# Latent attention: the context's values projected for all batches in packed tiles of 128 rows, in the stage before

## Chip, cores and metric

The kernel runs on the 8 cores of one Trainium2 chip. Each core works on 8 of the 64 batches and nothing passes between cores. The time is that of the slowest core, in device microseconds: 778.33 us, the median of 3 runs (777.1 to 778.45).

## The reference

Eight layers follow one another, attention and feed-forward in turn. All but the last pair keep x of 128 tokens by 128 features per batch; the context has 77 rows of 128 features per batch. The change concerns the last attention layer (L3, "latent attention"), in which the normalised context and the normalised x are both keys and values:

```python
x = _layernorm(features, gm, bm)          # features: the context, 77 rows
lat = _layernorm(latents, gl, bl)         # latents: x after six layers, 128 rows
q = (lat @ Wq)
kv_input = jnp.concatenate([x, lat], axis=1)
k = (kv_input @ Wk)
v = (kv_input @ Wv)                       # 16 heads of 64
...
out = jnp.einsum('bhqf,bhfd->bhqd', alphas, v)
return out @ Wo
```

The context's part of v depends on the input and on weights alone. The layer ahead of it (L2's feed-forward) is a mixture of 16 routed and 2 shared experts with a router that takes 4 of 16. All arithmetic of the products is float32.

## The kernel before

Eight phases run in order, each a loop over the 8 batches of the core: 0 attention, 1 experts, 2 attention, 3 experts, 4 tanh attention, 5 mixture, 6 (latent) attention, 7 quantised feed-forward. Each phase is written as a list of "heads" (its beginning) and "steps". `order_of_steps` puts them into one list, and each engine emits its own instructions in that order; so an engine runs strictly in program order, and semaphores join the engines. All but the last few heads of a phase (two for phase 5, seven for phase 6) are laid between the last steps of the phase before. Phase 7 has no steps of its own until the end: it is a guest in the gaps of phase 6's steps, beginning two batches later, and its VectorE chain for one batch is spread over some seven steps.

**Phase 5, `mixture`.** Four steps per batch. TensorE: `turn_x` transposes the normalised x (L1363), `route` makes the logits (L1367), `product_up` the hidden values (L1377), `turn_h` their transposes in three pieces (L1390), `product_down` the output (L1400). VectorE and GpSimd run the router: shift of the logits (L1013, L1015), power on GpSimd (L1019), probabilities, choice and gates, then the normalisation of a later batch (L72). PSUM banks 0 to 5 and 7 are used; bank 6 is not.

**Phase 6, `attention` with layer 3.** Four steps (head groups, g = 0 to 3) per batch. In a step TensorE turns probabilities of two steps ago (L297), makes the scores of this one (L269, L275, into the only score buffer, so they wait for the exponentials of the step before), and the value product of two steps ago (L324, L325). VectorE takes the maximum (L656), ScalarE the exponentials (L485), VectorE the reciprocal (L561) and the scaling (L564). Projections go through two banks in turn (6 and 7). `TURNS` lists them, with the bank by the parity of the index, and `AT` gives the step and slot (0 to 3) of each: "vc" is the context's half of the values (L226, 77 rows out, 512 columns, evacuated by ScalarE at L421 into `v`), "vx" that of x (L228, L423), "k" and "q" keys and queries (L219, L223). Slot 3 lies behind the value product. `value_product` waits at g = 2 for the evacuations of the last two value projections, as from there on it reads this batch's values.

**The guest, phase 7.** Its chain for one batch on VectorE: statistics and moments (L1809, L1811), rstd on GpSimd (L1828, L1830), normalisation (L1813), ten operations of a quantiser, ScalarE's tanh (L1868), silu and product (L1815, L1817), ten more of a quantiser ending in part_hq (L1600), which TensorE transposes at L1855; the output is added at L1819 and stored by SP (L2073) in pairs of batches.

**SP** issues the loads, waits for phase 2's last x before it loads phase 6's weights into `w2` (L2067), then waits for phase 7's results and stores them.

**Phase 4** ends with its last output projection on TensorE (L789, into bank 6), evacuated by VectorE at L933.

## Time and profile before

| | |
|---|---|
| time, median of 3 runs | 778.33 us (777.1 to 778.45) |
| the profiled execution's own time | 778.0 us |
| its slowest core (core 2): span, granted clock | 776.4 us, 0.968 |
| the other cores' spans | 771.9 to 775.5 us |
| TensorE (PE) busy | 709.0 us, 91% |
| VectorE (DVE) busy | 483.2 us, 62% |
| ScalarE (ACT) busy | 384.9 us, 50% |
| GpSimd (POOL) busy | 132.7 us, 17% |
| phase 5 / phase 6 of core 2, about | 478 to 530 us / 530 to 738 us |

The page counts an engine as busy while an instruction of its own runs. PEld is TensorE's weight load, which overlaps its products. A float32 product is two instructions. The clock is given as a share of 2.4 GHz, so 0.50 is the lower level, 1.2 GHz. In the timeline a bracket at the end of a row is the idle time of the engine just before it and what ended it; "issue" means that nothing the profile shows was waited for.

### The profile page before, as it was taken

To read this page: it belongs to the slowest core of one execution; us is meant where nothing else is said; L and a number is where in the kernel's file an instruction comes from. 1 tells how busy PE (TensorE), PEld (TensorE's weight loads), DVE (VectorE), ACT (ScalarE), POOL (GpSimd) and SP (SyncE) were. 2 spreads that over 40 slices of the span, in tenths; PEclk is the share of its full clock that TensorE was granted. 3 is DMA by queue.
4 is the path that set the end of the run, shared out by engine and by line. 5 is a ranking of instruction groups with operands and counts; after the bars stand their busy time and mean duration, and the time that the engine had idled before them with its cause. 6 is when DMAs were issued, how large, how long until landed. Compare 5 with 4: busy or idle time off the path is not lost.

```text
span 776.4 us, 18451 instructions; the slowest of 8 cores (771.9 to 776.4 us)
## 1 busy us (share of the span) xinstructions
PE 709.0 (91%) x5797; PEld 598.5 (77%) x5797; DVE 483.2 (62%) x1381; ACT 384.9 (50%) x985; POOL 132.7 (17%) x218
## 2 busy tenths in 40 slices
PE   6999899989999899999999997897999999999854
PEld 5777899877788799998888886685777777777632
DVE  2898567698888776764343434672545656755763
ACT  2677433265665522224434334355777777766620
POOL 2211242200000122111000004551002111201110
PEclk8999999999999999999999999799999999999895
DMA  8950000000000030000000000000000000000000
GB/s 156 321 193 2 2 1 2 2 1 2 1 1 2 2 110 1 3 1 2 2 1 1 2 1 2 1 1 2 2 1 2 2 1 8 2 1 8 1 8 7
DMA packets 4373, 16.72 MB, mean 22 GB/s; under 512 B 684, under 2 KB 3309, under 8 KB 3514
## 3 DMA queue, kind: packets, MB, share of 16 engines
q1 hardware_dynamic: 4138, 15.48, 7.0%
q8 instruction: 51, 0.84, 0.5%
q14 instruction: 40, 0.33, 0.1%
q10 hardware_dynamic: 144, 0.08, 0.1%
HBM read 15.03 MB, written 0.52 MB: 20 GB/s over the span
## 4 chain that ended last, share of the span: by engine, by line
PE 68%; DVE 12%; issue 11%; ACT 4%; POOL 3%; DVEq 1%; DMA 0%; POOLq 0%; ACTq 0%
PE banks L1130 8%; PE banks L297 6%; PE banks L1142 4%; PE banks L805 4%; PE banks L237 4%; PE banks L848 4%; PE banks L219 3%; PE banks L226 3%; PE banks L223 2%; PE banks L275 2%; POOL r_ex L1019 2%; PE banks L825 2%; PE banks L255 2%; PE banks L320 2%; PE banks L798 2%
## 5 line engine op out<-in xcount | busy, mean ns | idle before, releaser
L1130 PE MATMUL banks<-part_xn_t,w 128*128 128x128 f32 x768 | 101.5, 275 | 0.0
L1130 PEld LDWEIGHTS banks<-part_xn_t,w 128*128 128x128 f32 x768 | 93.4, 192 | 0.2 <-issue 0.2
L64 POOL TENSOR_SCALAR rstd<-moments 128x1 f32<-128x1 f32 x64 | 12.2, 190 | 460.3 <-DVE moments L58 460.0
L1142 PE MATMUL banks<-w,part_h 128*128 128x128 f32 x512 | 74.7, 279 | 0.0
L297 PE MATMUL banks<-constants,part_probs 128*77 128x128 f32 (+1 forms) x512 | 73.4, 279 | 0.2 <-issue 0.2
L297 PEld LDWEIGHTS banks<-constants,part_probs 128*77 128x77 f32 (+1 forms) x512 | 60.9, 149 | 9.6 <-issue 8.0
L1142 PEld LDWEIGHTS banks<-w,part_h 128*128 128x128 f32 x512 | 64.8, 192 | 0.8
L1019 POOL TENSOR_TENSOR r_ex<-constants,r_shifted 128x8 f32<-128x8 f32 (+1 forms) x24 | 50.8, 2116 | 71.8 <-DVE r_shifted L1015 71.8
L656 DVE TENSOR_REDUCE part_peak<-banks 128x4 f32<-128x820 f32 (+1 forms) x48 | 44.8, 933 | 26.4 <-PE banks L275 22.3
L1274 DVE SCALAR_TENSOR_TENSOR x_all<-banks,part_gates,x_all 128x128 f32<-128x128 f32 x128 | 44.3, 346 | 21.2 <-PE banks L1142 16.1
L485 ACT ACTIVATE part_probs<-banks,part_minus_peak 128x205 f32<-128x205 f32 x128 | 53.3, 432 | 2.4 <-DVE part_minus_peak L665 2.4
L1213 ACT ACTIVATE part_silu<-banks 128x256 f32<-128x256 f32 x64 | 24.5, 383 | 52.0 <-PE banks L1130 49.0
L454 ACT ACTIVATE part_probs_t<-banks 77x512 f32<-77x512 f32 x64 | 37.8, 591 | 19.8 <-PE banks L297 19.6
L564 DVE TENSOR_TENSOR part_probs<-part_probs,part_recip 128x820 f32<-128x820 f32 (+1 forms) x48 | 45.1, 939 | 3.4
L460 ACT ACTIVATE part_probs_t<-banks 77x512 f32<-77x512 f32 (+1 forms) x64 | 37.9, 592 | 6.1 <-PE banks L297 6.0
L66 POOL TENSOR_TENSOR rstd<-rstd,constants 128x1 f32<-128x1 f32 x64 | 36.3, 567 | 10.1 <-POOL rstd L64 0.9
L848 PEld LDWEIGHTS banks<-v,part_probs_t 78*128 78x128 f32 x256 | 32.2, 192 | 7.5 <-issue 7.5
L561 DVE RECIPROCAL part_recip<-part_total 128x8 f32<-128x8 f32 (+1 forms) x64 | 12.0, 188 | 32.4 <-ACT part_probs L485 30.2
L848 PE MATMUL banks<-v,part_probs_t 78*128 78x65 f32 x256 | 32.2, 269 | 0.0
L1244 DVE TENSOR_TENSOR part_h<-banks,part_silu 128x256 f32<-128x256 f32 x64 | 27.0, 422 | 7.6 <-ACT part_silu L1213 6.9
L275 PE MATMUL banks<-part_k_t,part_q_t 64*128 64x205 f32 x256 | 31.6, 366 | 0.0
L324 PE MATMUL banks<-part_probs_t,part_v 77*64 77x128 f32 x256 | 28.8, 293 | 2.8 <-ACT part_probs_t L460 2.5
(243 smaller groups left out, 1561.1 us busy)
## 6 DMA issues: line engine op xcount, KB each, us to landing
w<-in_w SPq DMA_DIRECT2D x1, 3076.0 KB, 23.5
w<-in_w SPq DMA_DIRECT2D x1, 2064.0 KB, 16.4
w<-in_w SPq DMA_DIRECT2D x1, 2060.0 KB, 15.2
w<-in_w SPq DMA_DIRECT2D x1, 2049.5 KB, 29.1
w<-in_w SPq DMA_DIRECT2D x1, 2049.0 KB, 11.2
w<-in_w SPq DMA_DIRECT2D x1, 1160.0 KB, 31.3
x_all<-in_x SPq DMA_DIRECT2D x4, 128.0 KB, 11.3
out_x<-x_all SPq DMA_DIRECT2D x4, 128.0 KB, 1.7
```

The source lines that it names most:

```text
L275: last = nc.tensor.matmul(score[:, r, c * NK:(c + 1) * NK], q_t[par][rows, ch * S:(ch + 1) * S], k_t[par][rows, ch * NK:(ch + 1) * NK], st ...
L297: last = nc.tensor.transpose(pt[part][0:height, j * 128:(j + 1) * 128], p[:, r, keys], k.ident)
L454: nc.scalar.activation(probs_t[0:C, 0, :], pt[0][0:C, :], ACT.Copy).then_inc(t0_free, 1)
L460: nc.scalar.activation(probs_t[0:height, 1, :], pt[1][0:height, :], ACT.Copy).then_inc(t1_free, 1)
L485: last = nc.scalar.activation(p[:, r, c * NK:(c + 1) * NK], score[:, r, c * NK:(c + 1) * NK], ACT.Exp, bias=minus_peak[:, h:h + 1], scale= ...
L564: nc.vector.tensor_tensor(p, p, recip[0][:, :].rearrange("p (r s) -> p r s", r=2).unsqueeze(3).to_broadcast([S, 2, SL, NK]), ALU.mult).the ...
L656: nc.vector.tensor_reduce(peak[:, :].rearrange("p (r s) -> p r s", r=2), heads_of(raw, NK), AX, ALU.max).then_inc(peak_done, 1)
L848: last = nc.tensor.matmul(pv[:, r, c * VD:(c + 1) * VD], probs_t[gg][:, r, c * S:(c + 1) * S], v[vp][:, gg * HG + 2 * c + r, :], start=Tru ...
L1019: self.nc.gpsimd.tensor_tensor(self.ex, self.k.euler[:, 0:1].to_broadcast([128, self.e]), self.shifted, ALU.pow).then_inc(self.r.ex_ready, 1)
L1130: last = nc.tensor.matmul(up(n)[:, j * 128:(j + 1) * 128], w_in[:, col:col + 128], xn_t[b % 2][:, :], start=True, stop=True)
L1142: last = nc.tensor.matmul(down[m % 2][:, i * 128:(i + 1) * 128], h[m % 4][:, (2 * i + c) * 128:(2 * i + c + 1) * 128], w_out[:, (u * PER + ...
L1274: nc.vector.scalar_tensor_tensor(out=row, in0=down[m % 2][:, i * 128:(i + 1) * 128], scalar=gates[bb % 2][:, e:e + 1], in1=row, op0=ALU.mu ...
```

## The change

The 16 "vc" projections leave phase 6. In their place:

- At step 4 of phase 4 GpSimd copies the normalised, transposed context of all batches out of `kv6` into one tile of 128 x 616 (`k.packed`, which lies in the place of the masks of phase 2).
- In phase 5, 616 rows of context are projected in five tiles of up to 128 rows, two halves of 512 columns each: ten products (`values_in`) into bank 6 and ten evacuations by ScalarE (`values_out`) into `k.row_tiles` (in the place of phase 3's weights). Numbers 0 and 1 stand in heads 6 and 7, ahead of the router product of head 6; the others in steps 1, 3, 5, 7, 11, 15, 19, 23 of 33. Number 0 waits until phase 4 has given back bank 6; each other one waits for the evacuation of the one before.
- SP moves the 77 rows of each batch to `v`, in one piece or in two where they lie in two tiles (`packed_rows`): 12 transfers. Batches 0 and 1 once phase 4 is done and their tiles are there, the others when the value products of two batches before have been made. Batches 6 and 7 are issued behind the first and the second store of the output.
- `value_product` at g = 2 waits for the transfer of its batch as well as for the two "vx" evacuations. "vx" 0 stays in slot 2 of step 0 but goes to bank 7; "vx" 1 stays in slot 0 of step 1.

```diff
-        TURNS = [("out", 0), ("vc", 0), ("vx", 0), ("vc", 1), ("vx", 1), ("xt", 0),
-                 ("k", 0), ("q", 0), ("k", 1), ("k", 2), ("q", 1), ("k", 3)]
-        AT = [(0, 0), (0, 1), (0, 2), (0, 3), (1, 0), (1, 1), (1, 3), (2, 1), (2, 2), (2, 3), (3, 1), (3, 2)]
+        TURNS = [("out", 0), ("vx", 0), ("vx", 1), ("xt", 0), ("k", 0), ("q", 0), ("k", 1), ("k", 2), ("q", 1), ("k", 3)]
+        AT = [(0, 0), (0, 2), (1, 0), (1, 1), (1, 3), (2, 1), (2, 2), (2, 3), (3, 1), (3, 2)]
...
             for i in VALUES[-2:]:
                 pe.wait_ge(w_free[i % 2], before(b, i) + 1)
+            pe.wait_ge(k.rows_in[b % 2], landed(b, C))
...
+        if n == 4:
+
+            pool.wait_ge(k.apart.copied, 2)
+            pool.wait_ge(*k.masks_read)
+            nc.gpsimd.tensor_copy(k.packed.rearrange("p (b c) -> p b c", c=C), k.kv6[:, :, 0:C]).then_inc(k.rows_packed, 1)
...
+    def values_in(pe, q):
+
+        t, half = divmod(q, 2)
+        rows = min(128, k.packed.shape[1] - 128 * t)
+        if q == 0:
+            take(pe, 6)
+            pe.wait_ge(k.loaded[6], k.loads[6])
+            pe.wait_ge(k.rows_packed, 1)
+        else:
+            pe.wait_ge(k.row_out, q)
+        nc.tensor.matmul(row_bank[0:rows, :], k.packed[:, 128 * t:128 * t + rows], k.w2[:, 2048 + 512 * half:2560 + 512 * half],
+                         start=True, stop=True).then_inc(k.row_full, 1)
+
+    def values_out(act, q):
+
+        t, half = divmod(q, 2)
+        rows = min(128, k.packed.shape[1] - 128 * t)
+        act.wait_ge(k.row_full, q + 1)
+        nc.scalar.activation(k.row_tiles[0:rows, t, 512 * half:512 * half + 512], row_bank[0:rows, :], ACT.Copy).then_inc(k.row_out, 1)
+
+    ROWS_AT = {1: 2, 3: 3, 5: 4, 7: 5, 11: 6, 15: 7, 19: 8, 23: 9}
+
     def tensor_head(pe, j):
         if j == 0:
             pe.wait_ge(k.loaded[phase], k.loads[phase])
+        if j in (6, 7):
+            values_in(pe, j - 6)
...
         if s > 0:
             turn_h(pe, b, s - 1)
+        if n in ROWS_AT:
+            values_in(pe, ROWS_AT[n])
         if s == 2 and b > 0:
             product_down(pe, b - 1)
...
         if j == 6:
             hidden(act, 0)
+        if j in (6, 7):
+            values_out(act, j - 6)
...
         else:
             h_out(act, b, s - 1)
+        if n in ROWS_AT:
+            values_out(act, ROWS_AT[n])
...
+def packed_rows(b, c):
+
+    at, end, pieces = b * c, (b + 1) * c, []
+    while at < end:
+        n = min(end, (at // 128 + 1) * 128) - at
+        pieces.append((at // 128, at % 128, at - b * c, n))
+        at += n
+    return pieces
+
+
+def landed(b, c):
+
+    return 16 * sum(len(packed_rows(i, c)) for i in range(b % 2, b + 1, 2))
...
             load(6, k.w2[:, 0:a["w6"].shape[1]], a["w6"])
+
+            def rows_in(b):
+                pieces = packed_rows(b, C)
+                sp.wait_ge(k.row_out, 2 * pieces[-1][0] + 2)
+                if b < 2:
+                    sp.wait_ge(*layers[4].x_ready(NB - 1))
+                else:
+                    sp.wait_ge(*k.rows_read(b - 2))
+                for t, row, key, n in pieces:
+                    sp.dma_start(k.row_values[b % 2][key:key + n, :], k.row_tiles[row:row + n, t, :]).then_inc(k.rows_in[b % 2], 16)
+
+            for b in range(6):
+                rows_in(b)
             for i in range(NB // k.x_group):
+                if i in (1, 2):
+                    for b in (6, 7)[i - 1:i]:
+                        rows_in(b)
```

## Rows read from the trace of the kernel before

**Rows 1.** The page's head and its first line on engines (busy, share, instructions).

```profile
span 776.4 us, 18451 instructions; the slowest of 8 cores (771.9 to 776.4 us)
...
PE 709.0 (91%) x5797; PEld 598.5 (77%) x5797; DVE 483.2 (62%) x1381; ACT 384.9 (50%) x985; POOL 132.7 (17%) x218
```

**Rows 2.** Timeline, the mixture's start and middle: start us, us, engine, line, operation, count.

```profile
475.88 2.02 PE L789 MATMUL banks<-w,part_o_t 128*128 128x128 f32 x16 [0.94 <-ACT part_o_t L884]
...
477.74 0.29 PE L1367 MATMUL banks<-w,part_xn_t 128*128 128x16 f32 x2
...
478.34 2.17 PE L1377 MATMUL banks<-w,part_xn_t 128*128 128x512 f32 x6 [0.31 <-ACT part_h L1441]
...
479.33 0.29 DVE L933 TENSOR_TENSOR part_y<-banks,bias_rows 128x128 f32<-128x128 f32 x1 [0.20 <-issue]
...
480.19 0.17 DVE L1013 TENSOR_REDUCE r_peak<-banks 128x1 f32<-128x16 f32 x1
...
488.27 0.45 PE L1363 MATMUL banks<-constants,xn 128*128 128x128 f32 x1 [4.39 <-DVE xn L72]
...
488.51 4.10 PE L1377 MATMUL banks<-w,part_xn_t 128*128 128x512 f32 x6
...
496.49 0.27 PE L1363 MATMUL banks<-constants,xn 128*128 128x128 f32 x1
...
501.70 0.27 PE L1363 MATMUL banks<-constants,xn 128*128 128x128 f32 x1
```

**Rows 3.** Timeline, latent attention's batch 1 (no guest yet).

```profile
557.07 1.02 PE L226 MATMUL banks<-w,kv 128*77 128x512 f32 x2
...
557.92 1.02 PE L228 MATMUL banks<-w,kv 128*128 128x512 f32 x2
...
561.15 0.38 ACT L472 ACTIVATE w<-banks 128x256 f32<-128x256 f32 x1 [0.90 <-PE banks L325]
...
562.17 0.59 ACT L421 ACTIVATE part_v<-banks 77x512 f32<-77x512 f32 x1 [0.63 <-PE banks L226]
...
562.66 0.42 ACT L485 ACTIVATE part_probs<-banks,part_minus_peak 128x205 f32<-128x205 f32 x1
...
564.54 0.30 PE L269 MATMUL banks<-mrow,ones 128*128 128x154 bf16 x2 [0.63 <-ACT part_probs L485]
```

**Rows 4.** Timeline, batch 0's second scores.

```profile
543.07 0.30 PE L269 MATMUL banks<-mrow,ones 128*128 128x154 bf16 x2 [1.18 <-ACT part_probs L485]
```

**Rows 5.** Timeline, batch 4 with its guest, and the same wait in batch 5.

```profile
637.97 0.56 POOL L1830 TENSOR_TENSOR part_rstd<-part_rstd,constants 128x1 f32<-128x1 f32 x1
...
639.57 0.18 DVE L561 RECIPROCAL part_recip<-part_total 128x4 f32<-128x4 f32 x1 [0.20 <-ACT part_probs L485]
...
649.53 0.51 DVE L1600 TENSOR_TENSOR part_hq<-part_qh_ratio,part_qh_scale 128x352 f32<-128x352 f32 x1
...
650.19 0.52 PE L1855 MATMUL banks<-constants,part_hq 128*128 128x128 f32 x3 [0.93 <-DVE part_hq L1600]
...
677.14 0.52 PE L1855 MATMUL banks<-constants,part_hq 128*128 128x128 f32 x3 [1.31 <-DVE part_hq L1600]
```

**Rows 6.** Timeline, the end of batch 6 and batch 7.

```profile
709.35 0.29 DVE L1819 TENSOR_TENSOR x_all<-x_all,banks 128x128 f32<-128x128 f32 x1 [0.65 <-PE banks L1858]
...
719.76 0.18 DVE L561 RECIPROCAL part_recip<-part_total 128x4 f32<-128x4 f32 x1 [0.47 <-ACT part_probs L485]
...
725.38 0.30 PE L269 MATMUL banks<-mrow,ones 128*128 128x154 bf16 x2 [1.89 <-ACT part_probs L485]
```

**Rows 7.** One stretch of the mixture: busy us of PE, PEld, DVE, ACT, POOL; clock.

```profile
504.00:510.00 6.00, 5.98 (x43) 4.81 (x43) 4.19 (x18) 3.22 (x7) 3.68 (x4) 1.00 0.00 1
```

**Rows 8.** Instructions that write the masks of phase 2, on GpSimd.

```profile
L1631 POOL TENSOR_SCALAR mask_hi<-mask_hi x1: 706/706/706, 37.9 to 37.9; 128x616 f32<-128x616 f32 x1
```

**Rows 9.** DMA issues: transfers, KB, us from issue to landing.

```profile
ctx_t<-in_ctx_t SPq DMA_DIRECT2D x1, 308.0 KB, 5.7
```

**Rows 10.** TensorE alone in ten microseconds of batch 7: busy us, clock, DMA.

```profile
720.00:730.00 10.00, 7.51 (x65) 0.82 0.01 2
```

More of the change, by code:

```diff
@@ L223, in project @@
                 last = nc.tensor.matmul(bank[:, j * S:(j + 1) * S], wq[:, ch * 128:(ch + 1) * 128], x_t[b], start=True, stop=True)
-        elif name in ("v", "vc"):
+        elif name == "v":
             n_v = min(512, wide)
@@ L419, in evacuate_act @@
             last = nc.scalar.activation(q_t[par][:, c * 512:(c + 1) * 512], bank[:, :], ACT.Copy)
-        elif name in ("v", "vc"):
+        elif name == "v":
             last = nc.scalar.activation(v[par][:, c * 512:(c + 1) * 512], bank[0:C, :], ACT.Copy)
@@ L720, in attention @@
     freed = (p_ready, G * NB) if FUSED else (s_free, FREED * G * NB)
+    if layer == 3:
+        k.row_values, k.rows_read = v, lambda b: (pv_full, G * (b + 1))
     me.released = {0: [freed], 1: [freed], 2: [(t0_free, G * NB)], 3: [(t1_free, G * NB)], 4: [(o_ready, G * NB)],
@@ L1345, in mixture @@
     xt, logits = k.psum[:, 7, 0:128], k.psum[:, 7, 128:128 + E]
+    row_bank = k.psum[:, 6, :]
     xt_full, xt_ready, up_full, act_done, h_ready = sem("xt_full"), sem("xt_ready"), sem("up_full"), sem("act_done"), sem("h_ready")
@@ L1554, in mixture @@
     me.released = {i: [(act_done, NB)] for i in range(3)}
-    me.released |= {3: [(ht_out, 3 * NB)], 4: [(ht_out, 3 * NB)], 5: [(x_done, NB)], 7: [(xt_ready, NB), router.shift_done(NB - 1)]}
+    me.released |= {3: [(ht_out, 3 * NB)], 4: [(ht_out, 3 * NB)], 5: [(x_done, NB)], 6: [(k.row_out, 10)], 7: [(xt_ready, NB), router.shift_done(NB - 1)]}
     me.x_ready = lambda b: (x_done, b + 1)
@@ L1998, in build @@
         k.ones_in, k.null_in, k.stored = sem("ones_in"), sem("null_in"), sem("stored")
+        k.row_full, k.row_out, k.rows_packed, k.rows_in = sem("row_full"), sem("row_out"), sem("rows_packed"), [sem(f"rows_in{i}") for i in range(2)]
+        k.packed, k.row_tiles = k.mask_hi[:, :, :].rearrange("p b c -> p (b c)"), k.w3[:, 1024:6144].rearrange("p (t n) -> p t n", n=1024)
         layers = k.layers = [Layer() for _ in range(PHASES)]
@@ L2021, in build @@
         set_up(range(0, PHASES, 2))
+        k.masks_read = layers[2].x_ready(NB - 1)
         order = order_of_steps(layers)
```

## The prediction

> **What bounds the kernel now.** I read the page first: TensorE is busy for 91% of the span [rows 1], so a product that goes away should count, unless another engine is the one waited for at that place. That has to be read stage by stage. The table of stretches shows the place where the clock of TensorE was half for a while, and the timelines of the two stages that the change touches show who waits for whom.
>
> In the mixture stage the time line of the start [rows 2] shows TensorE with nothing to do from the end of the last output projection of the tanh stage (475.88 + 2.02 = 477.9) but for a short router product at 477.74, then the products of batch 1 at 478.34 (2.17 us), and a long hole that ends at 488.27 with an idle time of 4.39 us, waited for: VectorE's normalised x, at the end of the router's chain. In the middle of the stage there is no hole: from 496.49 to 501.70 one batch takes 5.21 us of contiguous work [rows 2]. So the start of the stage is bound by the router's chain on VectorE and GpSimd, its middle by TensorE. And the six instructions of L1377 behind the hole took 4.10 us [rows 2] where the same six took 2.17 us before it [rows 2]: the clock had fallen to its lower level (1.2 GHz) after the hole.
>
> In the attention stage the batches are of three kinds. Batches 0 to 2: TensorE is contiguous but for the waits before scores, which need the exponentials of the step before (0.63 us in batch 1, 1.18 us in batch 0) [rows 3, 4]. Batches 3 to 5 have the quantised stage as a guest: VectorE works without a pause from the reciprocal at 639.57 to the end of part_hq at 649.53 + 0.51 = 650.04, and TensorE waits for it, 0.93 us in batch 4 and 1.31 us in batch 5 [rows 5]. Batches 6 and 7: the same, and in batch 7 TensorE waits 1.89 us before the scores of its third step [rows 6].
>
> **What goes away in attention.** Sixteen products of L226 (a pair of instructions, 1.02 us from start to end [rows 3]) and their 16 evacuations on ScalarE (0.59 us [rows 3]). In the stream a product holds TensorE from its start to the next one's: 557.07 to 557.92 = 0.85 us [rows 3]. If TensorE alone set the time, 16 x 0.85 = 13.6 us would go. It doesn't; product by product:
> - The first product of a batch (slot 1 of its first step) lies ahead of that step's scores with nothing else due: 0.85 us, in all eight batches.
> - The second lies behind the scores and the value product. What it really delays is ScalarE: in batch 1 the partial output leaves at 561.15 (0.38 us, so done at 561.53), then ScalarE stands until the second evacuation at 562.17, and only at 562.66 do the exponentials begin [rows 3]. Without it they begin at 561.53, 1.1 us sooner. The next scores at 564.54 wait for these exponentials [rows 3], TensorE itself is there 0.63 us sooner plus the 0.9 us of the product, so 1.1 us is gained. Batches 1 and 2: 0.85 + 1.1 = 1.95 us each, 3.9 together.
> - Batch 0: its first wait (the keys' evacuation) stays where it is, the first product after it goes; the exponentials are hardly held up there, and the scores at 543.07 move by 1.0 us, within their present wait of 1.18 us [rows 4]. 1.0 us.
> - Batches 3 to 5: the exponentials come sooner by 0.85 us and most of a second product, but VectorE cannot use that. Its reciprocal at 639.57 stands behind the normalisation that needs GpSimd's rstd, ready at 637.97 + 0.56 = 638.53 [rows 5], and this chain starts from the scores, which move by 0.85 us only. From there VectorE is full for 10.5 us. So part_hq moves by 0.9 us and the second product's time becomes a longer wait at L1855 (0.93 to some 1.5 us, 1.31 to some 1.9 us; the rest spreads over two earlier places). 0.9 x 3 = 2.7 us.
> - Batches 6 and 7: no attention norm stands ahead of the guest's operations, VectorE waited for the exponentials before the reciprocal at 719.76 (0.47 us) [rows 6] and for ScalarE's tanh ahead of that. I get the reciprocal at 718.25, limited by rstd: 1.5 us each, 3.0 together.
>
> Sum: 1.0 + 3.9 + 2.7 + 3.0 = 10.6 us gained. The bounds: 8 x 0.85 = 6.8 us if only the first products count, 13.6 us if all do.
>
> **What comes in, in the mixture stage.** Ten products of the same 512 columns with 128 rows of keys instead of 77. L228, with 128 columns of weights, takes the same 1.02 us as L226 with 77 [rows 3], so 0.85 us in the stream here too. The ten evacuations of 0.6 us go to ScalarE, which is busy for 3.22 us of six in this stage while TensorE has 5.98 [rows 7]; the next product to want them comes a batch or half a batch later. Four of the products stand in the start, six (at steps 5, 7, 11, 15, 19, 23) in the contiguous part: 6 x 0.85 = 5.1 us with nothing to hide them.
>
> The start, worked out on the rows. The first product takes bank 6 from the tanh stage, which is free when VectorE has evacuated the last output: 479.33 + 0.29 = 479.62 [rows 2]. That wait is new on TensorE, and queued behind it are the router product of batch 1 (477.74 before) and the products of batch 1. First product 479.7 to 480.56; router product to 480.85; VectorE reads its result at 480.93 instead of 480.19 [rows 2]: the router's chain starts 0.74 us later. The second product waits for ScalarE's evacuation of the first, some 481.4, to 482.3; batch 1's products then run 482.3 to 484.4 instead of 478.34 to 480.5, the transposes and the third and fourth products follow, and TensorE is through at 488.4 to 488.6. The chain now ends at 488.27 + 0.74 = 489.0. So these two fit into the old hole, and the hole shrinks to about 0.5 us.
>
> If the clock then stays at 2.4 GHz, batch 1 takes 5.21 + 2 x 0.85 = 6.91 us and batch 2 begins at 495.9 instead of 496.49: the lower clock cost 8.22 us (488.27 to 496.49) where 5.21 was due [rows 2], and that comes back. The other four products add 3.4 us: the stage ends 2.8 us later. But TensorE now has 1.8 us idle before the first product and 0.6 us before the second, with 1.1 us of work between: the clock can fall here instead. Then the second product and batch 1's run at double length, done at 487.0, the chain through the router product of batch 2 is late by some 1.7 us, and the stage ends 4.6 us later. Which of the two differs from core to core, as their clock changes at different places now. I take the middle, 3.7 us, and keep 2.8 and 5.8 (5.1 + 0.74, nothing returned) as ends.
>
> **Copies and DMA.** GpSimd's copy of 128 x 616 in the tanh stage costs about the 0.71 us of the mask operation of that shape [rows 8]; GpSimd has nothing but two small operations per batch there; nothing if that gap holds, 0.7 us on the norm if not. SP moves 308 KB per batch in one or two pieces, 12 in all. The nearest row is the context of 308 KB, 5.7 us [rows 9]; a piece is at most that large, so from nothing to 5.7 us per piece are my ends, and I reckon with 5.7. SP's order matters: the rows of batch 7 are issued behind the second output store, which waits for the sum at 709.35 [rows 6]; they are needed by the value product behind the scores at 725.38 [rows 6]. 16 us of margin against at most 11 us for two pieces, and batch 7 has one. Batch 6 comes behind the first store and has more. Bank 6 is given back at step 23 of 33, long before the attention stage takes it. The eight new waits on TensorE cost nothing then.
>
> The rows here show no copy from few partitions. The Trainium skill, DMA: Bandwidth & Descriptors, section Why a DMA increments its semaphore by 16 and not by 1, says that a copy is spread over the largest number of engines up to 16 that divides its outer size. By it the 51 rows of batch 1 go over 3 engines and the 76 of batch 4 over 4; with that page's fixed 2.0 us and 436 GB/s an estimate is about 5 us for each. No run here shows it yet, and no other number hangs on it.
>
> **Clock in the attention stage.** The longer waits at L1855 can let the clock fall there. In batch 7 a wait of 1.89 us was followed by a mean of 0.82 in the ten microseconds from 720 [rows 10], and the hole of 4.39 us by a fall too, while 1.31 us in batch 5 [rows 5] was not. 1.5 us (batches 3, 4) lies between, 1.9 us (batch 5) at the edge. A fall costs 1.7 to 3.4 us (3.4 to 6.8 us of dense work at half clock). I put in 0.8 us: half a fall.
>
> **Sum.** -10.6 + 3.7 + 0.8 = -6.1 us. The profiled execution took 778.0 us (span 776.4); the median of the three runs is 778.33. 778.33 - 6.1 = 772.2 us.
>
> **The rivals.**
> 1. *The second product counts everywhere and the clock holds.* For it: TensorE's 91%. Against: the full VectorE stretch in batches 3 to 5. 13.6 - 2.8 = 10.8 us less: 767.5 us.
> 2. *The clock of TensorE falls at L1855.* The place is batches 3 to 6, in front of part_hq. The product taken away was what kept TensorE busy there. Price 3.4 us per batch; with two batches the gain of 6.9 us (without my 0.8) is all but eaten, with four it is 13.6 - 6.9 = 6.7 us slower: 785 us. For it: 1.9 us of wait in batch 5. Against: batches 3 and 4 keep theirs at 1.5 us and batch 6 near 1.2 us. The decision is at a wait between 1.3 and 1.9 us. One or two falls: 775 to 778.5 us.
>  The Trainium skill, TensorE: Matmul & The Clock Gate, section Part 1: The HAM clock gate, says that the lower clock is the default and that activity lifts it, which speaks against taking work out of a stage that already waits. The trace agrees in batch 7.
> 3. *The mixture pays all and attention gains only the first products.* -6.8 + 5.8 + 0.8 = -0.2: 778.1 us, no change. For it: in every batch ScalarE or VectorE, not TensorE, releases one of the waits. Against: batch 1 [rows 3], where the second evacuation itself is the delay.
> 4. *The rows of values land late*, in batch 7. Needs 16 us for one piece. It would cost what exceeds that. Next to nothing.
>
> **How the numbers follow.** Likeliest case (770 to 775): 0.62. Rival 1, whole or half (under 770): 0.12. Rival 2 with one or two falls and rival 3 (775 to 778.5): 0.17; rival 2 in full or another new wait (over 778.5): 0.09. The range 769.0 to 776.6 leaves out the far part of rival 1 and all beyond two falls: about 2 in 10. A difference of 0.2%, 1.6 us, is what a measurement of this kernel can tell from none. Faster by more than that (under 776.8) 0.81, within it 0.10, slower 0.09.
>
> **What the new profile would show.** L226 of the attention stage gone; the first step of batches 1 and 2 shorter by about 2 us, the exponentials right behind the partial output; batch length in batches 3 to 5 down by 0.9 us with L1855 waiting 1.5 us or more; router chain at the mixture's start 0.7 us later, hole nearly closed, and 0.85 us more for each batch that holds a product. Wrong would be: a lower clock behind several of the L1855 waits; a wait of TensorE on the new DMA; the hole at the start of the mixture as long as before; batches 3 to 5 shorter by 1.8 us, which would mean that VectorE wasn't the bound.

## The result, and the profile after

| | before | after |
|---|---|---|
| time, median | 778.39 us | 774.8 us |
| ratio after / before | | 0.9957, 95% interval 0.9939 to 0.9976 |
| slowest core's span, profiled | 776.4 us | 774.2 us |
| mean of the 8 cores' spans, over the runs | 773.6 us | 768.7 us |

The change makes the kernel 3.4 us faster by the ratio (1.9 to 4.7), where 6.1 was forecast. The time lies in the range; the interval of the gain doesn't reach the forecast. Two of the six executions of the kernel before were slow (819.2 and 870.9 us, with a lower clock on one die); ratios and means of cores, here and below, leave such executions out, medians do not. The last row of the table is worth more than it looks (the mean before is that of the runs beside the experiments): the average core gained 4.9 us, the slowest, which is the time, less. Read the page's head, and then the spans of the cores:

```profile
span 774.2 us, 18451 instructions; the slowest of 8 cores (764.5 to 774.2 us)
...
PE 704.5 (91%) x5785; PEld 596.2 (77%) x5785; DVE 482.9 (62%) x1381; ACT 381.8 (49%) x979; POOL 133.3 (17%) x219
```

```profile
core 0: 765.2 us, clock 0.983
core 1: 774.2 us, clock 0.970
core 2: 767.1 us, clock 0.981
core 3: 773.0 us, clock 0.967
core 4: 773.8 us, clock 0.967
core 5: 766.8 us, clock 0.980
core 6: 773.7 us, clock 0.967
core 7: 764.5 us, clock 0.983
```

Before, the cores lay within 4.5 us [rows 1]. Now they fall into two groups: four at 764.5 to 767.1 us with a clock of 0.980 to 0.983, and four at 773.0 to 774.2 us with 0.967 to 0.970. Which cores are in the slow group, and how many, changes from run to run. Of the 7.8 us between the means of the two groups 2.9 lie ahead of the mixture (its first x turn comes at 463.7 to 464.8 us in the slow four, at 460.3 to 463.1 in the others), in stages that the change doesn't touch; 2.5 lie in the mixture, 1.5 in batch 0 and 0.9 in the tail, which is what comes behind batch 7's first scores.

**The mixture's start**, timeline of TensorE in core 1 (slow group; start us, us, engine, line, operation, count, idle before):

```profile
480.36 1.10 PE L1421 MATMUL banks<-w,mask_hi 128*128 128x512 f32 x2 [2.08 <-DVE part_y L935]
481.30 0.29 PE L1375 MATMUL banks<-w,part_xn_t 128*128 128x16 f32 x2
482.30 2.04 PE L1421 MATMUL banks<-w,mask_hi 128*128 128x512 f32 x2 [0.71 <-ACT w L1429]
484.14 4.05 PE L1385 MATMUL banks<-w,part_xn_t 128*128 128x512 f32 x6
487.98 0.42 PE L1371 MATMUL banks<-constants,xn 128*128 128x128 f32 x1
```

and in core 0 (fast group):

```profile
476.75 1.10 PE L1421 MATMUL banks<-w,mask_hi 128*128 128x512 f32 x2 [2.08 <-DVE part_y L935]
...
478.69 1.10 PE L1421 MATMUL banks<-w,mask_hi 128*128 128x512 f32 x2 [0.71 <-ACT w L1429]
479.62 2.10 PE L1385 MATMUL banks<-w,part_xn_t 128*128 128x512 f32 x6
481.56 0.27 PE L1371 MATMUL banks<-constants,xn 128*128 128x128 f32 x1
```

L1421 is `values_in`. The waits of these two cores are the same to a hundredth: 2.08 us for bank 6, 0.71 for the first eviction. But behind them core 1 runs at half the clock (4.05 us for the six instructions that take 2.10 in core 0), and its next x turn comes 7.62 us after the first packed product where core 0's comes after 4.81. This is the fall that the prediction called possible; it came in four cores of eight. In core 3, another of the slow group, one sees how early the clock fell:

```profile
479.29 1.25 PE L1421 MATMUL banks<-w,mask_hi 128*128 128x512 f32 x2 [2.08 <-DVE part_y L935]
480.33 0.45 PE L1375 MATMUL banks<-w,part_xn_t 128*128 128x16 f32 x2
481.37 2.04 PE L1421 MATMUL banks<-w,mask_hi 128*128 128x512 f32 x2 [0.60 <-ACT w L1429]
```

The router product takes 0.45 us where it takes 0.29 in cores 0 and 1, so the clock was down before the second wait began; cores 4 and 6 show the same 0.45, and in core 1 the clock falls as the second wait begins.

To measure what it costs I use one mark, from the first x turn of the mixture to the first scores of latent batch 0: 72.5 to 74.0 us before, 76.3 in the fast group now, 78.7 to 78.8 in the slow one. The first of attention's removed products (0.85 us) lies inside it. Against the core on which the prediction was worked out (core 2 of before, 74.0 us) the mixture pays 76.3 + 0.85 - 74.0 = 3.15 us in one group and 78.8 + 0.85 - 74.0 = 5.65 in the other; experiment 4, which keeps the removed product, gives 3.1 and 5.6. (The 3.65 in the expectations below is taken against the cores of before that had 73.5.)

**Latent batch 0.** The wait before the second scores was 1.18 us [rows 4]. Core 1 now, and the table of stretches at and behind it (us, busy PE, PEld, DVE, ACT, POOL, granted clock, DMA share, GB/s):

```profile
548.20 0.30 PE L268 MATMUL banks<-mrow,ones 128*128 128x154 bf16 x2 [1.96 <-ACT part_probs L485]
548.43 0.97 PE L274 MATMUL banks<-part_k_t,part_q_t 64*128 64x205 f32 x8
549.39 1.31 PE L218 MATMUL banks<-kv,w 128*128 128x205 f32 x4
```

```profile
482.00:488.00 6.00, 5.70 (x9) 2.63 (x9) 2.33 (x7) 0.75 (x2) 4.52 (x3) 0.50 0.14 43
548.50:552.00 3.50, 3.50 (x21) 3.10 (x21) 2.90 (x6) 1.95 (x7) 0.07 (x1) 0.69 0.00 0
```

The wait is 1.96 us, and in the same four cores the clock falls behind it for 3.4 us (the second stretch has 0.69 in the mean). Their batch 0 takes 21.4 to 21.5 us from first scores to first scores; the other four take 19.9. Before, all took 20.4.

**The other batches** became shorter by about what was forecast. Batch 1, core 1:

```profile
565.05 0.30 PE L268 MATMUL banks<-mrow,ones 128*128 128x154 bf16 x2 [0.39 <-ACT part_probs L485]
...
567.42 0.39 ACT L472 ACTIVATE w<-banks 128x256 f32<-128x256 f32 x1 [1.08 <-PE banks L325]
567.74 0.43 ACT L485 ACTIVATE part_probs<-banks,part_minus_peak 128x205 f32<-128x205 f32 x1
...
569.65 0.30 PE L268 MATMUL banks<-mrow,ones 128*128 128x154 bf16 x2 [0.33 <-ACT part_probs L485]
```

The exponentials stand right behind the partial output, with no eviction between. In the kernel before they began 1.13 us after the partial output was done (561.53 to 562.66) [rows 3].

The wait for the guest's part_hq, in the same core:

```profile
625.94 0.52 PE L1893 MATMUL banks<-constants,part_hq 128*128 128x128 f32 x3 [1.33 <-DVE part_hq L1638]
651.39 0.52 PE L1893 MATMUL banks<-constants,part_hq 128*128 128x128 f32 x3 [1.33 <-DVE part_hq L1638]
677.20 0.52 PE L1893 MATMUL banks<-constants,part_hq 128*128 128x128 f32 x3 [1.68 <-DVE part_hq L1638]
702.10 0.52 PE L1893 MATMUL banks<-constants,part_hq 128*128 128x128 f32 x3 [0.93 <-DVE part_hq L1638]
```

They were 0.93 and 1.31 us in batches 4 and 5 [rows 5]; now 1.33 and 1.68. No core's clock falls behind any of them.

### The profile page after: what moved, and what is told of

It reads as the page before. It is cut to its first block, busy times and chain, and to the rows that moved or that the text cites. A ratio compares the mean times of both kernels' runs of the same rounds, so it can differ in the third digit from the quotient of the medians.

```text
span 774.2 us, 18451 instructions; the slowest of 8 cores (764.5 to 774.2 us)
## 1 busy us (share of the span) xinstructions
PE 704.5 (91%) x5785; PEld 596.2 (77%) x5785; DVE 482.9 (62%) x1381; ACT 381.8 (49%) x979; POOL 133.3 (17%) x219
## 4 chain that ended last, share of the span: by engine, by line
PE 65%; DVE 13%; issue 12%; ACT 5%; POOL 3%; DVEq 1%; DMA 1%; POOLq 0%; ACTq 0%
PE banks L1137 8%; PE banks L296 5%; PE banks L1149 4%; PE banks L807 4%; PE banks L236 4%; PE banks L850 4%; PE banks L218 3%; PE banks L274 2%; PE banks L222 2%; PE banks L827 2%; PE banks L320 2%; PE banks L1385 2%; PE banks L254 2%; PE banks L800 2%; PE banks L1408 2%
## 5 line engine op out<-in xcount | busy, mean ns | idle before, releaser
L1149 PEld LDWEIGHTS banks<-w,part_h 128*128 128x128 f32 x512 | 64.8, 192 | 0.9 <-issue 0.2
L472 ACT ACTIVATE w<-banks 128x256 f32<-128x256 f32 x32 | 12.3, 384 | 38.9 <-PE banks L325 38.9
```

The lines of the kernel that those rows point to most:

```text
L1149: last = nc.tensor.matmul(down[m % 2][:, i * 128:(i + 1) * 128], h[m % 4][:, (2 * i + c) * 128:(2 * i + c + 1) * 128], w_out[:, (u * PER + ...
```

## The experiments

Three marks are read in each trace: the stretch of the mixture (first x turn to first scores of latent batch 0), the lengths of batches 0 to 6 from first scores to first scores (one holds the second product of its batch and the first of the next), and where the granted clock is half. All cores of one kernel agree to 0.1 us in a mark unless a fall lies in it (but for one batch 0, named in experiment 10). The falls were read in one profiled execution of each kernel, all eight cores; the times are of all its executions.

**1. No packed product in the mixture's head.**

```diff
-    ROWS_AT = {1: 2, 3: 3, 5: 4, 7: 5, 11: 6, 15: 7, 19: 8, 23: 9}
+    ROWS_AT = {1: (0,), 2: (1,), 3: (2, 3), 5: (4,), 7: (5,), 11: (6,), 15: (7,), 19: (8,), 23: (9,)}
...
-        if j in (6, 7):
-            values_in(pe, j - 6)
```

> The changed kernel, with its ten packed products still all in the mixture stage, but none in the eight steps of its head: products 0, 1, 2, 3 move to steps 1, 2, 3, 3 of the batches and the rest stay. Theory (two terms): the changed kernel's loss in the mixture is (i) about 3.65 us of TensorE and ScalarE work and waits, which any core pays, and (ii) a fall of TensorE's clock to half at the mixture's start, in the cores where it comes (four of eight in the profiled run), about 2 us more, because the wait of product 1 for product 0's eviction (0.7 us) opens a second gap right behind the 2.08 us one. With that gap gone no core falls at the mixture's start; the stretch from the mixture's first x turn to latent batch 0's first scores is at most 76.3 us in every core (changed kernel 76.2 or 78.8), and the slowest core is 1.5 to 3 us faster than the changed kernel: 771.5 to 773.5. Rival A (the fall has another cause, for instance the 2.08 us gap alone): some cores still show 78.8 and the time is 774 to 776. Rival B (the products cost the same wherever they are put, and the difference between cores is chance): 774.8.

Measured: 772.3 us, ratio to before 0.9936 (0.992 to 0.9952). The stretch is 76.0 us in all eight cores, and none falls at the mixture's start. By rival B some cores would have stayed at 78.8. Rival A isn't settled: the edit takes away the wait of 2.08 us for bank 6 together with the one of 0.7. In core 0:

```profile
481.50 1.02 PE L1421 MATMUL banks<-w,mask_hi 128*128 128x512 f32 x2
...
483.36 1.10 PE L1421 MATMUL banks<-w,mask_hi 128*128 128x512 f32 x2 [0.40 <-ACT w L1429]
...
485.29 1.10 PE L1421 MATMUL banks<-w,mask_hi 128*128 128x512 f32 x2 [0.73 <-ACT w L1429]
487.23 1.10 PE L1421 MATMUL banks<-w,mask_hi 128*128 128x512 f32 x2 [0.84 <-ACT w L1429]
488.16 0.27 PE L1371 MATMUL banks<-constants,xn 128*128 128x128 f32 x1
```

The two terms of the loss are separate: the fall goes with the waits ahead of products 0 and 1, 76.0 against 78.8 us. Which wait lets the clock go wasn't tested, but my theory, the second one, doesn't fit the trace of the changed kernel: in three of its four slow cores the router product ahead of that wait is already slow. The first wait, 2.08 us, is the likelier cause. The time came out as expected, the mechanism I gave for it did not. The rows show a leftover: four products through one bank stand 1.9 us apart, and the last one ends behind the x turn's input, which VectorE had finished 1.3 us before. Two cores of eight still fell in batch 0 (21.4 us there).

**2. The gap of batch 0 filled**, with a product that nothing reads (the whole edit).

```diff
         in_slot(b, g, 3, project)
+        if layer == 3 and i == 0:
+            take(pe, 4)
+            nc.tensor.matmul(pv, k.ident, wv[:, 0:512], start=True, stop=True)
```

> The changed kernel, plus one 512-column product of TensorE that nothing reads, in latent batch 0, in the wait ahead of its second scores. Theory: in the profiled run this wait is 1.96 us in the changed kernel (1.18 before, as the two products that lay ahead of it are gone), TensorE's clock falls to half there in four of eight cores, and their batch 0 is 21.4 us instead of 19.9. With the wait filled no core falls there: batch 0 is 19.9 to 20.2 us in every core, and the cores that had fallen gain 1.3 to 1.5 us; those that had not are unchanged. Slowest core: 773 to 774 (the fall at the mixture's start stays). Rival (the wait is not what lets the clock fall, the work around it is): batch 0 stays at 21.4 us in some cores and the time at 774.8 or above, by the 0.2 us that the added product takes.

Measured: 774.4 us, ratio 0.9956 (0.9942 to 0.997). Core 0:

```profile
542.72 1.13 PE L388 MATMUL banks<-w,constants 128*128 128x512 f32 x2
...
546.19 0.30 PE L268 MATMUL banks<-mrow,ones 128*128 128x154 bf16 x2 [1.05 <-ACT part_probs L488]
```

The wait is 1.05 us, batch 0 is 19.9 to 20.0 us in all eight cores, none falls there, and the filler costs batch 0 nothing. Five cores still fall at the mixture's start (one of them for 3.4 us, the others 6.8). So it is the unfilled wait that let the clock go in batch 0. The total hardly moved (ratio 0.9956, the changed kernel's was 0.9957), less than the 0.8 to 1.8 us I expected: the slowest core of a run is picked by the mixture's fall and by what comes in the tail (62 to 65 us from batch 7's first scores, by its own falls of 3.4 or 6.8 us).

**3. Both, in useful form**: as 1, and product 9 in batch 0's wait, into bank 4.

```diff
+        if layer == 3 and i == 0:
+            take(pe, 4)
+            k.values_in(pe, 9, pv)
...
                 last.then_inc(p_ready, 1)
+                if i == 0:
+                    k.values_out(act, 9, pv)
```

> The two edits before this in one useful form: products 0 to 3 behind the mixture's head, and product 9 not in the mixture but in latent batch 0's wait, where it takes the place of the unread product. Theory: no fall at either place, and one product with its eviction (about 0.4 us of the mixture) in time that was idle. All cores alike between 766.5 and 769.5 us, which is 1.1 to 1.5 per cent faster than the kernel before and faster than the changed kernel. Rival (the spread of the cores in the changed kernel has nothing to do with the two gaps): about 774, as in the changed kernel. Rival 2 (product 9's eviction delays the exponentials of batch 0): batch 0 longer by up to 0.9 us, 768 to 770.5.

Measured: 772.1 us, ratio 0.9931 (0.9918 to 0.9945). The profiled cores lie between 765.0 and 769.6 us without a fall before the tail, as expected, but batch 0 is 20.4 us (rival 2), and the median is 2.6 us above my upper number. Against experiment 1 the second edit brought 0.2 us, which is within the intervals.

**4. The mixture's half of the change alone.**

```diff
-        TURNS = [("out", 0), ("vx", 0), ("vx", 1), ("xt", 0), ("k", 0), ...
+        TURNS = [("out", 0), ("vc", 0), ("vx", 0), ("vc", 1), ("vx", 1), ("xt", 0), ...
...
-            for b in range(6):
-                rows_in(b)
```

> The mixture's part of the change alone: the ten packed products and their evictions stay in the mixture, but attention makes its context values per batch as before, and no rows are moved (what the packed products give is not used). Theory: from the mixture's first x turn to latent batch 0's first scores 77.1 us in cores without a fall at its start and 79.6 in the others (before 73.5; the packed products cost 3.65 or 5.7), all batches of attention as before (20.4, 24.0, 24.1, 26.6, 26.7, 27.0, 26.6, tail 62 to 63), and a time of 782 to 784. Rival (the row transfers or their buffers cost something in the mixture or in attention): the stretch is shorter than that, 75 to 76, and the time 779 to 780.

Measured: 785.7 us, ratio 1.0113 (1.0094 to 1.0131). The stretch is 77.1 us in five cores and 79.5 to 79.6 in three; every batch is as before (20.3, 24.0, 24.1, 26.6, 26.6, 27.0, 26.6). These are the changed kernel's 76.3 and 78.8 with the first product back (0.8 us), without any row transfer in the kernel, so the mixture's loss doesn't come from DMA. The time is 1.7 us above my upper number: core 1 has 66.2 us in the tail, where 62.0 to 63.6 was seen before.

**5. The attention half alone**: both context products of a batch cut to 8 columns in the kernel before, which leaves the context's values out of its result.

```diff
-            last = nc.tensor.matmul(bank[0:C, 0:n_v], ctx_in, wv[:, c * n_v:(c + 1) * n_v], start=True, stop=True)
+            n_c = 8 if name == "vc" else n_v
+            last = nc.tensor.matmul(bank[0:C, 0:n_c], ctx_in, wv[:, c * n_v:c * n_v + n_c], start=True, stop=True)
```

> The kernel before (mixture untouched, no packed products, no row moves), with both of the context's value products of a latent batch and their evictions cut from 512 columns to 8. The first product of the weighted sum then reads 77 rows of the x values in their place, so the context's values are left out of the result. This is the attention half of the change by itself, without its DMAs and its new waits. Theory (the attention half is TensorE and ScalarE time that went, the row moves are hidden): batches as in the changed kernel, 19.9, 22.2, 22.2, 25.5, 25.5, 25.8 and 24.9 us from first scores to first scores, each longer by up to 0.3 us for what is left of the two products, the stretch of the mixture 73.4 to 74.0 less 0.8, and 767 to 769 us. TensorE's clock falls at about 545 in some cores, as in the changed kernel, which makes batch 0 21.4 there. Rival (the row moves, or the eight waits for them, cost something in the changed kernel): batches 3 to 7 are shorter here than in the changed kernel by 0.3 us or more each.

Measured: 768.8 us (two runs), ratio 0.9886 (0.9867 to 0.9904), which is 9.0 us less. The slowest core's time doesn't split into the two halves (8.8 us more in experiment 4, 9.0 less in this one, 3.4 less for the change), the mean of the cores does: 5.2 more, 8.1 less, and another 1.5 less, by which the change's seven batches in the table below are shorter than this kernel's, make 4.4 less, where the change has 4.9.

**6 and 7. The second product alone, the first alone.** The same edit with `c in (1,)` or `c in (0,)`.

> As the one before, but only the second of the two products of a batch is cut to 8 columns (the weighted sum then reads the first half of the context's values for all heads, so the second half is left out). The prediction's split: the first product is worth 0.85 us in every batch; the second 1.1 in batches 1 and 2, next to nothing in batches 3 to 5 (0.05), 0.65 in batches 6 and 7. From first scores to first scores, where a length holds the second product of its batch and the first of the next, before 20.4, 24.0, 24.1, 26.6, 26.7, 27.0, 26.6: by this theory 20.3, 22.9, 23.0, 26.5, 26.6, 26.9, 25.9. Rival (rival 1 of the prediction, the second counts in full everywhere): 19.6, 23.1, 23.2, 25.7, 25.8, 26.1, 25.7. The clock falls ahead of batch 0's second scores only if the second product is what kept TensorE busy there; I expect no fall, as the first product stays.

> The kernel before with only the first of the two context value products of a latent batch, and its eviction, cut to 8 columns (the weighted sum reads the second half of the context's values for all heads, so the first half is left out). With the second alone cut, the lengths fell by 0.1, 1.15, 1.0, 0.35, 0.35, 0.3, 0.7 us, and with both by 0.4, 1.7, 1.6, 0.95, 1.0, 1.0, 1.3. Theory (the first product is worth its full time on TensorE wherever it stands, the second only what its batch's other engines let through): batches 1 to 6 shorter by 0.6 to 0.85 us each, the stretch of the mixture by 0.85, batch 0 (which holds the first product of batch 1) by 0.4 to 0.85, and 772 us. The parts add up: first plus second equals both within 0.2 us per batch. Rival (the two hide each other, either alone would give most of the gain): first plus second exceeds both by 0.5 us per batch or more.

Measured: 774.3 us, ratio 0.9959 (0.9944 to 0.9975), for the second alone; 773.7 us, ratio 0.9947 (0.9931 to 0.9964), for the first. The lengths, us:

| batch | 0 | 1 | 2 | 3 | 4 | 5 | 6 | mixture stretch |
|---|---|---|---|---|---|---|---|---|
| before | 20.4 | 24.0 | 24.1 | 26.6 | 26.7 | 27.0 | 26.6 | 72.5 to 74.0 |
| first cut | 20.1 | 23.4 | 23.4 | 26.0 | 26.0 | 26.3 | 26.0 | 71.7 to 73.3 |
| second cut | 20.3 | 22.8 | 23.1 | 26.3 | 26.3 | 26.7 | 25.9 | 72.4 to 73.5 |
| both cut | 20.0 | 22.3 | 22.5 | 25.7 | 25.7 | 26.0 | 25.3 | 71.9 to 73.3 |
| the change | 19.9 | 22.2 | 22.2 | 25.5 | 25.5 | 25.8 | 24.9 | 76.3 or 78.8 |

Batches with a fall are left out of it (21.4 to 21.8 us for batch 0: one core with both cut, three with the second cut, none with the first). First plus second equals both within 0.1 us in every batch, so neither hides the other. The first is worth 0.5 to 0.7 everywhere but in batch 0 (0.3). The second is worth 1.2 and 1.0 us in batches 1 and 2, 0.3 to 0.4 in batches 3 to 5, 0.7 in batch 6: the prediction's split, but for batches 3 to 5, where it had 0.05. The change is shorter than "both cut" in each batch (by 0.1 to 0.4; an 8-column product still takes its slot), so the row moves and the eight waits cost attention nothing. I had expected no fall in batch 0 with the second alone cut; three cores fell, and with the first alone cut none did. Core 1 of the second shows why:

```profile
539.67 0.30 PE L270 MATMUL banks<-mrow,ones 128*128 128x154 bf16 x2 [1.82 <-ACT part_probs L488]
```

The second product stood in that wait, and it alone kept it at 1.18 us: with the first alone cut the wait is 1.17 to 1.18 us in all eight cores.

**8. What the old hole cost**: four unread products of 512 columns in the 4.39 us hole of the kernel before.

```diff
+        if n in (1, 2, 3):
+            if n == 1:
+                take(pe, 6)
+            for _ in range(2 if n == 3 else 1):
+                nc.tensor.matmul(k.psum[:, 6, :], k.ident, w_up[:, 0:512], start=True, stop=True)
```

> The kernel before with four 512-column products of TensorE that nothing reads in the 4.39 us hole at the mixture's start. This measures what the lower clock behind that hole costs the kernel before, and so what of it the changed kernel gets back. Theory: the hole is filled without delay of the router's chain (third x turn at 23.86 us from the first, as before), no core falls to half clock at 482 to 484, and the next x turn comes 5.2 to 5.4 us later instead of 7.4 to 8.2: the stretch to latent batch 0's first scores is 71.0 to 71.3 instead of 72.5 to 74.0, and the slowest core gains 1.5 to 2.5 us. The ten packed products at a steady clock then cost 5.9 us (76.0 with them at full clock, without the first product of attention's 0.85), where the prediction had 5.1 plus 0.74. Rival (the lower clock is hidden behind VectorE's and GpSimd's work): the stretch stays above 72.5.

Measured: 776.05 us, ratio 0.9978 (0.9968 to 0.9987). Core 3:

```profile
483.40 1.88 PE L1434 MATMUL banks<-w,constants 128*128 128x512 f32 x4
486.86 0.30 PE L1363 MATMUL banks<-constants,xn 128*128 128x128 f32 x1 [1.58 <-DVE xn L72]
487.00 2.16 PE L1377 MATMUL banks<-w,part_xn_t 128*128 128x512 f32 x6
```

The six instructions behind the hole take 2.16 us where they took 4.10 [rows 2], no core falls in the mixture, and the stretch is 71.1 us in all eight. So the fall was in every core before and cost 1.4 us in one core, 2.3 to 2.4 in three and 2.8 to 2.9 in four. Only part of it reached the time, 1.7 us by the ratio: the tail became 1.1 us longer in the mean of the cores (62.1 to 65.1 us, 62.0 to 63.6 before), with its falls at other places. What is won back in one stage can so be half lost in a later one; why the tail's falls moved isn't shown. At a steady clock the ten packed products cost 76.0 + 0.85 - 71.1 = 5.75 us in the first experiment's places.

**9. The first four packed products earlier**: the third version, with

```diff
-    ROWS_AT = {1: (0,), 2: (1,), 3: (2, 3), 5: (4,), 7: (5,), 11: (6,), 15: (7,), 19: (8,)}
+    ROWS_AT = {0: (0,), 1: (1,), 2: (2,), 3: (3,), 5: (4,), 7: (5,), 11: (6,), 15: (7,), 19: (8,)}
```

> The third version again (no products in the mixture's head, product 9 in latent batch 0's wait), with products 0 to 3 in steps 0, 1, 2, 3 instead of 1, 2, 3, 3. There the four stood 1.9 us apart, as each waits for the eviction of the one before it out of the one free bank, and the fourth ended 1.3 us after the x turn behind it was ready. Theory: all four start 1.0 us sooner and end inside the hole, the x turn comes at 23.9 to 24.0 us from the first instead of 24.8, everything behind it is 0.8 to 0.9 us sooner, no core falls at the mixture's start, and the time is 771.2 us (the version before it 772.1). Rival (product 0 in step 0 delays the router's chain, which is then late by what TensorE gains): the x turn at 24.8 or later and the time unchanged.

Measured: 771.7 us, ratio 0.9919 (0.9904 to 0.9933). In all cores the x turn behind the hole comes 23.85 us after the first, as in the kernel before (24.8 in the third version), and the stretch is 74.3 us (75.2 in the third version). Two cores of eight fell in batch 0 (21.9 to 22.0 us, else 20.4). Core 3, one of them:

```profile
542.06 0.30 PE L268 MATMUL banks<-mrow,ones 128*128 128x154 bf16 x2 [1.07 <-ACT part_probs L490]
542.29 0.97 PE L274 MATMUL banks<-part_k_t,part_q_t 64*128 64x205 f32 x8
543.74 1.33 PE L218 MATMUL banks<-kv,w 128*128 128x205 f32 x4 [0.49 <-ACT kv L404]
```

The wait is filled down to 1.07 us, but product 9's eviction on ScalarE makes a second one of 0.49 us behind it.

**10. That eviction moved** to a pause of ScalarE in the next step.

```diff
         in_slot(b, g, 1, evacuate_act)
+        if layer == 3 and i == 1:
+            k.values_out(act, 9, pv)
...
-                if i == 0:
-                    k.values_out(act, 9, pv)
```

> The fourth version, with the eviction of product 9 moved on ScalarE from behind the first exponentials of latent batch 0 to behind the eviction of the x turn in the next step, where ScalarE stands 1.2 us waiting for TensorE. In the fourth version it holds two evictions up, TensorE then waits 0.48 us for the second ahead of the keys' product, and batch 0 is 20.4 us where the changed kernel has 19.9. Theory: that wait goes, batch 0 is 19.9 to 20.0 us, and with one gap less the clock falls in batch 0 in fewer cores (it was two of eight, 21.9 us there): 771.2 us, against 771.7. Rival (the 0.5 us is the product itself, not its eviction): batch 0 stays at 20.4 and the time at 771.7.

Measured: 769.3 us (768.9 to 771.0), ratio to before 0.9903 (0.9886 to 0.9919). Core 1:

```profile
543.37 0.30 PE L268 MATMUL banks<-mrow,ones 128*128 128x154 bf16 x2 [1.07 <-ACT part_probs L492]
543.60 0.97 PE L274 MATMUL banks<-part_k_t,part_q_t 64*128 64x205 f32 x8
544.56 0.93 PE L218 MATMUL banks<-kv,w 128*128 128x205 f32 x4
```

The 0.49 us are gone, batch 0 is 20.0 us (20.2 in one core), none of the eight falls before the tail, and their spans lie between 765.7 and 767.1 us. The same arithmetic as the change, at 7.5 us less than before by the ratio instead of 3.4. Against experiment 9 the ratio gives 1.2 us, and the two intervals overlap; 0.4 of it is the wait, the rest may be that the slowest of eight cores no longer has a fall in batch 0, which isn't shown (eight profiled cores, four timed runs). The tail is longer here as well, 64.8 to 65.3 us in six cores.

## Why the prediction was right, and where not

- **Attention, 10.6 us gained: right in its parts for batches 1 and 2, near in the sum by misses that cancel.** In the cores without a fall in batch 0 the lengths fell by 0.5, 1.75, 1.8, 1.15, 1.2, 1.15 and 1.7, and the first product gave 0.8: 10.05 us. The tail gave at most 0.4 where the clock falls in it for 3.4 us (62.0 to 62.2 us before, but for one core with 63.6; 61.7 to 62.0 now), and nothing in the slow group (62.9 and 62.9 to 63.2). By steps: batch 1's second scores come 4.60 us after its first, 1.1 sooner, as worked out. Batches 3 to 5 gave 0.3 more each than VectorE's full stretch was thought to allow; the waits at part_hq are 1.33, 1.33 and 1.68 us, where 1.5, 1.5 and 1.9 were given. Against that, batch 0 gave 0.5 of its 1.0, batches 1 and 2 gave 0.1 to 0.2 less each, and the tail at most 0.4 of the 0.65 due there.
- **The mixture, 3.7 us lost: this is the term that failed.** Both of its cases came, each in four cores, and both were too cheap: 2.8 us for a steady clock (measured 3.15), 4.6 for a fall (5.65). And the middle of two cases is the wrong number for eight cores when the time is that of the slowest: a fall in some of the cores is the fall. The prediction's own upper end, 5.8, was the value to take. That is 2.0 of the 2.7 us that were missed. In the profiled execution the four cores with the fall are the four slowest, and experiment 1, without the fall, is 1.6 us faster by the ratio.
- The chain is where both were too cheap. The x turn behind the hole was to be 0.74 us later and is 1.1 later with a steady clock (24.99 us from the first x turn, 23.86 before). The first packed product starts 0.36 us behind the end of the evacuation that frees bank 6, where 0.08 was reckoned, and holds TensorE for 0.93 instead of 0.86. Core 0's evacuation, to be read with its 476.75 above:

```profile
476.10 0.29 DVE L935 TENSOR_TENSOR part_y<-banks,bias_rows 128x128 f32<-128x128 f32 x1 [0.20 <-issue]
```

 Behind a fall the x turn was to be 2.4 later (0.74 + 1.7) and is 3.7 (27.6). The credit for the old fall, 3.0 us, was right for that core (2.9 by experiment 8), and each packed product in the contiguous part costs 0.81 us, near the 0.85 that was given.
- **Clock in attention, 0.8 us at L1855: wrong place.** No fall there, even behind 1.68 us. It came in batch 0, 1.5 us in the slow group. The prediction had "within their present wait of 1.18 us" and asked only when the scores would come, not how long TensorE would then stand: the removed second product had filled the wait. Rival 2 named the mechanism ("the product taken away was what kept TensorE busy there") and put it at part_hq. This is the other term: 1.5 in place of 0.8, 0.7 us.
- The sum with what was measured, for the slow group, whose tail gave nothing: -10.05 + 5.6 + 1.5 = -2.95 us; the ratio says -3.4 (-4.7 to -1.9).
- **Rivals.** Rival 1 falls: the second product does not count in full in batches 3 to 5 (experiment 6). Rival 3 falls: the second is worth 1.0 to 1.2 us in batches 1 and 2. Rival 4 falls: no wait of TensorE for a row transfer stands in the slowest core's trace, and the lengths say the same for the others.
- **DMA hidden: right.** GpSimd's copy took 0.70 us, as given, and the mixture begins at about the same times as before. The stretches of core 1 in which the rows of batch 2 (one piece of 77 rows, first two lines) and of batch 4 (76 rows and 1 row) move:

```profile
574.00:574.50 0.50, 0.50 (x7) 0.50 (x6) 0.00 (x0) 0.50 (x4) 0.27 (x1) 1.00 0.74 188
574.50:575.00 0.50, 0.50 (x7) 0.50 (x6) 0.00 (x0) 0.50 (x5) 0.00 (x0) 1.00 0.59 188
...
619.00:619.50 0.50, 0.50 (x7) 0.50 (x6) 0.40 (x4) 0.46 (x3) 0.00 (x0) 1.00 0.28 58
619.50:620.00 0.50, 0.50 (x7) 0.50 (x6) 0.40 (x3) 0.50 (x5) 0.00 (x0) 1.00 0.26 71
620.00:620.50 0.50, 0.50 (x5) 0.50 (x5) 0.40 (x3) 0.50 (x4) 0.19 (x1) 1.00 0.27 66
```

 77 rows moved within 2.5 us at a share of 0.6 to 0.7 of 16 engines; 76 rows took 4 us at 0.26 to 0.28, about four engines. The Trainium skill, DMA: Bandwidth & Descriptors, section Why a DMA increments its semaphore by 16 and not by 1, has a copy spread over the largest number of engines up to 16 that divides its outer size, 11 for 77 and 4 for 76. The trace agrees. The prediction's estimate from that page, about 5 us, holds a fixed part, so it is to be counted from the issue: from 617.63 to about 623, 5.3 us. The two pieces of batch 1 (51 and 26 rows), issued at 493.4 and 494.2, end at 499.3, 5.9 us for the first. That is a little over the 5.7 reckoned as the most; no wait hangs on it.

## What to carry to other kernels

When work is taken out of an engine, ask of each removed piece what it did for the wait it stood in, not only whether the wait hides it: a product that costs nothing may be what keeps the clock up, and the work that a change brings in is best put into the gap that it opens. With several cores, a loss that comes by chance in some of them is to be taken in full, since the slowest is timed; and a gain in one stage is to be checked against the later ones, where the clock may fall at another place. Work moved into a hole wants free buffers as much as free time: through one bank each product waits for the eviction of the last, and that spacing decides how many fit.

## What the hardware showed that was not expected

- The same wait of 2.08 us, or of 1.96 us, is followed by half the clock in four cores and by the full clock in four others of the same execution. Waits of 1.68 us at part_hq were never followed by a fall in the changed kernel, one of 1.07 with a second of 0.49 us behind it was in experiment 9, in two cores of eight, and in none in experiment 3, where the waits were the same. What decides between the cores isn't settled by these rows.
- Half clock lasted 3.4, 6.8 or 10.2 us at the mixture's start and 3.4 us in batch 0, in every core that was read, also where dense work began at once behind the gap.
- One program's cores start the mixture 3.4 us apart before the change (461.0 to 464.4 us from their own starts) and 4.5 us after it (460.3 to 464.8), from stages that the change doesn't touch. This spread and the tail's (61.4 to 66.2 us over all versions) remain in the time of every version here.
